# Graph attention: one merged set of inverse roots per graph on GpSimd

## What was changed

In graphs b = 1 to 5, the variance of the output of graph b-1 and that of the input of graph b+2 get their epsilon in one VectorE operation, at the place where the input's stood, and GpSimd makes one set of three operations (power, negation, shift) over both halves, at the place of the input's set. The set of the output in head slot 2 goes away for these graphs. What waited for `p_shift` n+1 now waits for `ln_shift` n+4, for n up to 4. The first and the last graphs keep single sets. The tile `minus_half` is twice as wide.

```diff
@@ -106,7 +106,7 @@
 
 
         ident = sb("ident", [P, P], F32)
-        minus_half = sb("minus_half", [P, T], F32)
+        minus_half = sb("minus_half", [P, 2, T], F32)
         w_sb = sb("w_sb", [P, F], F32)
         a12 = sb("a12", [P, 2, DH], F32)
         wa_prod = sb("wa_prod", [P, 2, F], F32)
@@ -268,6 +268,12 @@
 
         block = ctx.enter_context(nc.Block())
 
+        def out_shift(n):
+
+            if isinstance(n, int) and n >= Bn - 3:
+                return p_shift, n - (Bn - 3) + 1
+            return ln_shift, n + 4
+
         def settle(eng):
 
             eng.sem_inc(waits_met, 1)
@@ -361,7 +367,7 @@
         @block.gpsimd
         def _(pool):
             pool.memset(ident[:, :], 0.0).then_inc(ident_zero, 1)
-            pool.memset(minus_half[:, :], -0.5).then_inc(consts, 1)
+            pool.memset(minus_half[:, :, :], -0.5).then_inc(consts, 1)
             pool.wait_ge(ident_zero, 1)
             pool.affine_select(out=ident[:, :], in_=ident[:, :], compare_op=ALU.not_equal, fill=1.0, base=0,
                                pattern=[[-1, P]], channel_multiplier=1).then_inc(consts, 1)
@@ -376,12 +382,12 @@
             def load_adj(n):
                 pool.dma_start(tiles(adj8[:, :, :]), nodes(graph(adj, n))).then_inc(adj_ld, 16)
 
-            def inverse_roots(n, half, roots, negated, done):
-                pool.tensor_tensor(rs[:, half, :], var[:, half, :], minus_half[:, :], ALU.pow).then_inc(roots, 1)
+            def inverse_roots(n, halves, roots, negated, done):
+                pool.tensor_tensor(rs[:, halves, :], var[:, halves, :], minus_half[:, halves, :], ALU.pow).then_inc(roots, 1)
                 pool.wait_ge(roots, n + 1)
-                pool.tensor_scalar(nrs[:, half, :], rs[:, half, :], -1.0, None, ALU.mult).then_inc(negated, 1)
+                pool.tensor_scalar(nrs[:, halves, :], rs[:, halves, :], -1.0, None, ALU.mult).then_inc(negated, 1)
                 pool.wait_ge(negated, n + 1)
-                pool.tensor_tensor(shift[:, half, :], mv[:, half, :, 0], nrs[:, half, :], ALU.mult).then_inc(done, 1)
+                pool.tensor_tensor(shift[:, halves, :], mv[:, halves, :, 0], nrs[:, halves, :], ALU.mult).then_inc(done, 1)
 
             def gen(b, p, h):
 
@@ -401,7 +407,7 @@
             pool.wait_ge(consts, CONSTS)
             for n in range(2):
                 pool.wait_ge(ln_var, n + 1)
-                inverse_roots(n, n, ln_roots, ln_neg, ln_shift)
+                inverse_roots(n, slice(n, n + 1), ln_roots, ln_neg, ln_shift)
             gen(0, 0, 0)
             gen(0, 0, 1)
 
@@ -424,19 +430,19 @@
                     if h == (2 if post else 5) and ahead:
                         pool.wait_ge(mask_ps, (b + 2) * K)
                         load_adj(b + 2)
-                    if h == 2 and post:
-                        pool.wait_ge(p_var, b)
-                        inverse_roots(b - 1, 1, p_roots, p_neg, p_shift)
+                    if h == 2 and not ahead:
+                        pool.wait_ge(p_var, b - (Bn - 3))
+                        inverse_roots(b - (Bn - 2), slice(1, 2), p_roots, p_neg, p_shift)
                     if h == 3 and ahead:
                         pool.wait_ge(ln_var, b + 3)
                         pool.wait_ge(hT_ps, b + 2)
-                        inverse_roots(b + 2, 0, ln_roots, ln_neg, ln_shift)
+                        inverse_roots(b + 2, slice(0, 2 if post else 1), ln_roots, ln_neg, ln_shift)
                         scale_rows(b + 2)
 
             for b in range(Bn):
                 batch(b, b % 2, b < Bn - 1, b > 0, b < Bn - 2)
-            pool.wait_ge(p_var, Bn)
-            inverse_roots(Bn - 1, 1, p_roots, p_neg, p_shift)
+            pool.wait_ge(p_var, 3)
+            inverse_roots(2, slice(1, 2), p_roots, p_neg, p_shift)
 
 
         @block.tensor
@@ -674,7 +680,7 @@
                 last.then_inc(ln_done, 1)
 
             def unit_out(n, dst, t0=0, t1=T, front=False):
-                act.wait_ge(p_shift, n + 1)
+                act.wait_ge(*out_shift(n))
                 settle(act)
                 act.wait_ge(values_done, (n + 3) * 2 if front else Bn * 2)
                 settle(act)
@@ -786,7 +792,7 @@
                                            mterm_bank(q)[:, c, :], ALU.mult, ALU.add).then_inc(summ_done, 1)
 
 
-            def ln_in(n, source=x_ln, half=0):
+            def ln_in(n, source=x_ln, half=0, both=False):
                 if half:
                     dve.wait_ge(x_second_ld, 16)
                 else:
@@ -801,7 +807,10 @@
                 for t in range(T):
                     v.bn_aggr(mv[:, half, t, :], stats[:, t, :]).then_inc(ln_mv, 1)
                 dve.wait_ge(ln_mv, (n + 1) * T)
-                v.tensor_scalar(var[:, half, :], mv[:, half, :, 1], EPS, None, ALU.add).then_inc(ln_var, 1)
+                halves = slice(0, 2) if both else slice(half, half + 1)
+                if both:
+                    dve.wait_ge(p_mv, (n - 2) * T)
+                v.tensor_scalar(var[:, halves, :], mv[:, halves, :, 1], EPS, None, ALU.add).then_inc(ln_var, 1)
 
             def unit_in_rest():
 
@@ -816,7 +825,7 @@
                                 ALU.mult).then_inc(mask_done, 1)
 
             def unit_out(n, t0, t1):
-                dve.wait_ge(p_shift, n + 1)
+                dve.wait_ge(*out_shift(n))
                 for t in range(t0, t1):
                     v.tensor_scalar(agg[:, t, :], agg[:, t, :], rs[:, 1, t:t + 1], shift[:, 1, t:t + 1], ALU.mult,
                                     ALU.add).then_inc(p_unit_dve, 1)
@@ -913,23 +922,22 @@
                                 rd.rearrange("p t (h a) -> p t h a", a=1).broadcast_to([P, T, h1 - h0, DH]),
                                 ALU.mult).then_inc(p_agg, 1)
 
-            def out_stats(n, pieces=1, between=None):
+            def out_stats(n, pieces=1, alone=True):
                 dve.wait_ge(p_agg, n + pieces)
                 for t in range(T):
                     v.bn_stats(stats2[:, t, :], agg[:, t, :]).then_inc(p_stats, 1)
-                if between:
-                    between()
                 dve.wait_ge(p_stats, (n + 1) * T)
                 settle(dve)
                 dve.wait_ge(ln_shift, 2)
                 settle(dve)
                 if not is_zero(n):
-                    dve.wait_ge(p_shift, n)
+                    dve.wait_ge(*out_shift(n - 1))
                     settle(dve)
                 for t in range(T):
                     v.bn_aggr(mv[:, 1, t, :], stats2[:, t, :]).then_inc(p_mv, 1)
-                dve.wait_ge(p_mv, (n + 1) * T)
-                v.tensor_scalar(var[:, 1, :], mv[:, 1, :, 1], EPS, None, ALU.add).then_inc(p_var, 1)
+                if alone:
+                    dve.wait_ge(p_mv, (n + 1) * T)
+                    v.tensor_scalar(var[:, 1, :], mv[:, 1, :, 1], EPS, None, ALU.add).then_inc(p_var, 1)
 
             def affine(n, z, t=slice(0, T), k=0):
                 if isinstance(n, int) and n == Bn - 1 and t.start:
@@ -1025,12 +1033,12 @@
                         add_up(b - 1, 1 - p)
                     if h == 1 and post:
                         normalise(b - 1)
-                        out_stats(b - 1)
+                        out_stats(b - 1, alone=not ahead)
                     if h == 2:
                         if front:
                             keep_scores(b + 1, 1 - p)
                         if ahead:
-                            ln_in(b + 2)
+                            ln_in(b + 2, both=post)
                     if h == 3 and not post:
                         lower_beta()
                     if h == 4 and front:
```

## The program it belongs to

```python
h = jnp.maximum(_layernorm(x), 0.0)             # x: (8, 1024, 128)
# _L0_gnn_ref, H = 8 heads of 16:
Wh = (x @ W).reshape(Bx, Nx, H, HEAD_DIM)
s1 = jnp.einsum('bnhd,d->bnh', Wh, a1)
s2 = jnp.einsum('bnhd,d->bnh', Wh, a2)
e = s1[:, :, None, :] + s2[:, None, :, :] + edge_emb[edge_types]   # edge_types is adj
e = jnp.where(e > 0, e, 0.2 * e)
e = jnp.where((adj == 0)[..., None], -1e9, e)
alpha = jax.nn.softmax(e, axis=2)
h = jnp.einsum('bijh,bjhd->bihd', alpha, Wh).reshape(Bx, Nx, OUT_F)
mu = jnp.mean(h, axis=-1, keepdims=True)
var = jnp.mean(jnp.square(h - mu), axis=-1, keepdims=True)
hn = (h - mu) * jax.lax.rsqrt(var + LN_EPS) * ln_gamma + ln_beta
out = x_in + jax.nn.elu(hn)                     # x_in: the (8, 1024, 128) input
```

## The kernel as it stood

| | |
|---|---|
| time, median of 3 | 501.29 us (501.2 to 501.7) |
| the profiled execution's own time | 504.45 us |
| its span | 502.5 us |
| DVE (VectorE) busy | 448.4 us, 89% |
| ACT (ScalarE) busy | 430.6 us, 86% |
| PE (TensorE) busy | 419.1 us, 83% |
| POOL (GpSimd) busy | 408.0 us, 81% |
| granted TensorE clock, mean | 0.919 of full |
| POOL power, 16 times | 40.0 us, with 46.2 us idle before it |
| POOL tiles of `g`, 158 times | 330.7 us, 32.8 us idle before them |

### Profiler output for the unedited kernel

The page is one execution under the profiler, slowest core; times in us unless marked ns, Lnnn a source line. Parts: engine busy times, 40 slices in busy tenths (PEclk is TensorE's granted clock), DMA queues, the critical chain, the costliest instruction groups (busy, mean ns, idle before and its releaser), DMA issues.

```text
span 502.5 us, 15984 instructions
## 1 busy us (share of the span) xinstructions
PE 419.1 (83%) x6730; PEld 410.6 (82%) x6730; DVE 448.4 (89%) x701; ACT 430.6 (86%) x497; POOL 408.0 (81%) x234
## 2 busy tenths in 40 slices
PE   7938989989979889788988999889979999598730
PEld 7828979988979789788987989879979999598730
DVE  4286889889899999999999999999899979997895
ACT  2399699899879998999989998999979998999402
POOL 3169999999999599978999599989999896869601
PEclk9778989979999999999999799989988899799965
DMA  7490767508802774137802773137702062110021
GB/s 136 52 376 7 83 254 148 106 6 95 344 25 85 73 255 141 52 56 95 326 28 85 75 261 132 44 57 103 308 1 85 3 254 87 47 41 1 1 85 42
DMA packets 14900, 56.02 MB, mean 111 GB/s; under 512 B 1648, under 2 KB 2544, under 8 KB 10736
## 3 DMA queue, kind: packets, MB, share of 16 engines
q1 hardware_dynamic: 12656, 46.62, 24.7%
q0 software_dynamic: 2176, 8.39, 17.1%
HBM read 75.71 MB, written 4.46 MB: 160 GB/s over the span
## 4 chain that ended last, share of the span: by engine, by line
DVE 35%; PE 18%; issue 18%; ACT 17%; POOL 10%; DVEq 1%; ACTq 0%; POOLq 0%
ACT g L638 16%; DVE g L766 10%; PE acc L539 7%; POOL g L396 6%; DVE sumg L770 6%; PE mps L560 4%; DVE xp L875 3%; POOL rs L380 2%; PE acc L448 2%; DVE stats L919 2%; DVE fps L942 2%; PE fps L526 2%; DVE agg L912 2%; DVE xp L867 1%; POOL xn L411 1%
## 5 line engine op out<-in xcount | busy, mean ns | idle before, releaser
L638 ACT ACTIVATE g<-s1bc,bigs 128x1024 fp8e4<-128x1024 f32 x346 | 364.7, 1143 | 0.0
L396 POOL TENSOR_SCALAR g<-s1bc,bigs 128x1024 uint8<-128x1024 f32 x158 | 330.7, 2093 | 32.8 <-DMA s1bc<-s_rows 13.4
L539 PE MATMUL acc<-xp,g 128*128 128x102 bf16 x4096 | 212.8, 214 | 26.9 <-DVE g L766 15.7
L539 PEld LDWEIGHTS acc<-xp,g 128*128 128x128 fp8e4 x4096 | 206.9, 99 | 29.4 <-issue 28.3
L766 DVE TENSOR_TENSOR g<-g,mask 128x2048 uint32<-128x2048 uint32 x64 | 150.8, 2357 | 23.0 <-POOL g L396 18.6
L560 PE MATMUL mps<-xp,mask 128*128 128x136 bf16 x1536 | 118.6, 237 | 1.9 <-ACT mask L654 1.9
L560 PEld LDWEIGHTS mps<-xp,mask 128*128 128x128 fp8e4 x1536 | 113.4, 99 | 2.2 <-issue 2.2
L380 POOL TENSOR_TENSOR rs<-var,minus_half 128x8 f32<-128x8 f32 x16 | 40.0, 2502 | 46.2 <-DVE var L932 35.1
L770 DVE TENSOR_REDUCE sumg<-acc 128x272 f32<-128x816 f32 x64 | 63.8, 997 | 0.2
L484 PE MATMUL fps<-ident,xn 128*128 128x128 f32 x96 | 21.8, 313 | 10.9 <-DVE x_res L949 10.9
L484 PEld LDWEIGHTS fps<-ident,xn 128*128 128x128 f32 x96 | 17.2, 224 | 11.5 <-issue 11.5
(11 more groups left out here) (80 smaller groups left out, 363.3 us busy)
## 6 DMA issues: line engine op xcount, KB each, us to landing
s1bc<-s_rows SPq DMA_DIRECT2D x32, 1024.0 KB, 6.4
adj<-in_adj_dram POOLq DMA_DIRECT2D x8, 1024.0 KB, 13.8
x_res<-in_x_dram SPq DMA_DIRECT2D x9, 512.0 KB, 3.7
x_ln<-in_x_dram SPq DMA_DIRECT2D x7, 512.0 KB, 6.6
out_dram<-x_res SPq DMA_DIRECT2D x7, 512.0 KB, 2.8
out_dram<-x_res SPq DMA_DIRECT2D x2, 256.0 KB, 2.0
s_rows<-sT SPq DMA_DIRECT2D x8, 32.0 KB, 4.9
w_sb<-in_L_gnn_W_dram SPq DMA_DIRECT2D x1, 64.0 KB, 3.5
```

The lines of the kernel that those rows point to most:

```text
L396: pool.tensor_scalar(gu8[:, h % NG, j, :], s1bc[:, h, :], BIG, bigs2[p][:, j, h:h + 1], ALU.mult, ALU.add).then_inc(gen_pool, 1)
L539: last = nc.tensor.matmul(acc[h % 2][:, t, 0:CP].rearrange("p (a c) -> p a c", a=PARTS), g8[:, h % NG, j, t * P:(t + 1) * P], xp16[p][:, j ...
L638: nc.scalar.activation(g8[:, h % NG, j, :], s1, ACT.Relu, bias=bigs2[p][:, j, h:h + 1], scale=BIG, saturate=False).then_inc(gen_act, 1)
```

## Measured

Change in run time: +0.99%.

The merged kernel takes 507.33 us (505.39 to 509.58, 4 runs) against 501.50 us for the kernel before on the same chip: ratio 1.0099, 95% interval 1.0071 to 1.0127. It is slower by 1%. The profiled execution took 505.86 us, its span is 504.1 us, at a mean granted TensorE clock of 0.919 of full, as before.

The account below looks back on a forecast made before the run. The prediction took VectorE as the nearly full engine, with no slack on GpSimd from the roots on. 5 x (1.4 - 0.2) = 6 us, less about 1.5 absorbed: 501.3 + 4.5 = 505.8 us, range 500.0 to 509.5.

Parts of the forecast that it names:

- the removed set of roots stood in idle time: GpSimd's set at 225.87, with its 3.21 us wait: removing it only makes GpSimd idle longer ahead of the next set.
- the power's cost goes with its elements: GpSimd's merged power, 16 elements per partition in place of 8: about 3.1 us, 1.4 more than 1.67.
- this way has no slack: GpSimd from the roots at 232.75 to tiles ended at 241.68 runs without a gap; VectorE's AND follows at 241.71.
- the term per graph: Five merged graphs: each adds 1.4 us of longer GpSimd power, less 0.2 us of removed VectorE work; 6 us in sum.
- The 1.5 us taken off as absorbed: Part of the 6 us sum, about 1.5 us, expected to vanish where VectorE is not the one waited for.
- the 0.2 us per graph: Gain on VectorE in five graphs from removing one operation of 0.17 us, counted as 0.2 us each.
- The strongest way to the other side: GpSimd's power cost nearly fixed, VectorE keeps its 0.2 us in five graphs: 500.2 us; faster by over 0.2% had chance 0.25.

## Review

### Why the prediction came out right in time, and what it missed

The main cause: the power over 16 elements, and VectorE's long AND beside it, made the way on GpSimd from the start of the power to the end of the row scaling longer, and VectorE, the fullest engine, has no slack behind it. A hold is what happens where the AND comes first: the GpSimd instruction beside it takes some 2 us more; where no hold lengthens it, its time is called free. Summed over the five graphs in which the sets are merged, the way grew from 30.15 to 37.36 us. It reached VectorE in two forms. In the three graphs with a hold, VectorE waited 2.4 to 2.5 us for GpSimd's tiles, 7.4 us in sum, where the kernel before had two such waits, 2.5 us in sum. In the two others it waited for nothing, but its next AND ran into the later row scaling and took 3.15 and 3.16 us, where 2.31 to 2.40 were usual. From the AND beside the power to the third AND, VectorE took 53.76 us in five graphs in place of 48.61: 5.15 more, of the 5.8 us between the medians; the two profiled executions as a whole are 1.6 us apart.

With two small VectorE operations put between variance and AND, no power of these graphs is held in either kernel. The way on GpSimd is then 27.29 us merged and 23.23 before, so 4.1 us of the 7.2 are the wider set and 3.1 the holds. By VectorE's time 4.05 of the 5.15 us are the wider set. In time, the order that ends the holds took 1.6% off the merged kernel and 0.8% off the kernel before; by that, most of the 1% is holds. How much is due to each stays open.

The forecast was 505.8 us, in a range from 500.0 to 509.5, and slower as the likeliest. Measured were 507.33 us, 1.0% over the kernel before (0.7 to 1.3%). Point by point:

- That the removed set of roots stood in idle time was right for graphs 2 to 4. After the change GpSimd waits about 7.3 us ahead of the power at one place, where it had waited 3.2 and 1.7 us at two. It was wrong for graphs 1 and 5. There the output's power was held (2.92 and 3.68 us for 1.67), GpSimd came 0.18 us late to the input's, that power was held too (3.64 and 3.63), and so was the row scaling (4.03 and 3.94 for 1.90). Merging freed graph 1: 5.46 us for the way in place of 8.24. The forecast had no such gain.
- That the power's cost goes with its elements was right: 1.67 us for 8, 2.94 for 16, so 1.27 more, where 1.4 had been estimated from the negation's 0.69 us. That negation was itself held: it ran up to the end of the AND, and free it takes 0.24 to 0.27 us. So behind the longer power the negation is shorter, and the way on GpSimd grows by 0.88 us in a graph without holds, not by 1.27 or 1.4.
- That this way has no slack was right where it becomes longer. The forecast read it from an AND at 241.71 us that follows tiles ended at 241.68; that AND waited for nothing, as VectorE's own small operation before it (241.47, 0.26 us) ended just then too. In the kernel before with only the input's power made twice as wide and nothing moved, the time rose by 0.91% (0.61 to 1.20%), the whole loss. But in graphs without holds the loss does not come as late tiles, as the forecast had it: it comes as the AND that the row scaling lengthens.
- The step that failed is the term per graph, 1.4 us in all five. The way on GpSimd did not grow by a constant: it changed by -2.8, +4.3, +0.9, +4.3 and +0.6 us. That the sum came near the measured time is in part luck: a gain and the larger losses offset one another, and holds were no part of the forecast. The trace before had shown the cause: powers of 3.63 to 3.69 us beside others of 1.67, and row scalings of 1.90 and 4.03.
- The 1.5 us taken off as absorbed had no number behind it, and no run measures such a term. Nor is the 0.2 us per graph shown that the removed VectorE operation was to give: without holds and with eight powers the merged kernel took 496.27 us and the kernel before 498.26, with overlapping intervals.
- The strongest way to the other side was that a nearly fixed cost of the power brings 500.2 us. That way fails as well. The merged kernel with eight powers in place of 16 (the output of five graphs scaled by other roots) took 506.98 us, 0.82% over the kernel before. A hold had moved on to the next instruction: the held power ended earlier, and the row scaling then fell just behind the next AND (3.94 us for 1.90). With VectorE's order unchanged the time fell only with a subtraction in place of the power, to 0.91% under the kernel before; the set was then through ahead of that AND.

On the holds themselves: when GpSimd's power started 0.04 to 0.18 us behind the AND, it took 2.0 to 2.1 us more, the length of the AND being 2.29 us; 0.9 us behind, it took 1.25 more. When it started 0.12 or 0.13 us ahead, it took its free 1.67 or 2.94. Within 10 ns both happened, with 2.2 us more where it was held. The Trainium skill, on the page SBUF — State Buffer, section "Who interferes with whom", says that a VectorE instruction with two inputs in SBUF contends with a GpSimd instruction that reads SBUF. The trace agrees: the AND reads two tiles of SBUF, and the 5.10 us stand against 2.94. The Trainium skill, on the same page, section "SBUF: two separate sides", says that whichever starts first has the shared pair of ports for its whole instruction and the other fully blocks. The trace agrees for an AND that is first, and nearly for the row scaling (236.04 to 237.94 us): an AND that started at 236.93 took 3.15 us, 0.86 over its 2.29, of an overlap of 1.01. It does not agree for the power: ANDs that started 0.12 us behind a power of 2.94 us took 2.28 us and not over 5.

What stays open: why the merged kernel met the AND first in graphs 2 and 4, and not in 1 and 3. All four power starts lie within 10 ns of the AND's, and the kernel before, with the same 10 ns, was free in 2, 3 and 4. Each pattern of holds is that of one profiled execution, and executions of one kernel lie up to 7 us apart; whether the pattern differs between them was not shown. The granted TensorE clock does not explain the times: the merged kernel took 509.58 us at 0.935 of full and 508.79 at 0.896.

### What to carry to other kernels

When GpSimd lies on a path without slack, look at the longest and shortest instance of each of its small instructions, not at the mean: here 1.67 and 3.7 us for the same power were the sign that a VectorE instruction beside it held it up. A hold looks like busy time in a profile and not like a wait. Do the same for VectorE's long instructions beside GpSimd's, here ANDs of 2.31 and 3.15 us. Price a merge by the time from release to the last result that is waited for. And where one VectorE result releases both GpSimd and VectorE's own next long instruction, try work that has to be done anyway between the two: 0.12 us of lead went with 1.6% here.

### What was not expected of the hardware

- A GpSimd power costs by the element: 0.22 us for a subtraction over 16 elements per partition, 1.67 us for a power over 8, 2.94 us over 16, so by the two sizes an estimate of 0.16 us for each element and 0.4 us fixed.
- Less than the trace can print decides over 2.2 us. Power and AND at 232.47 and 232.48 us gave 2.94 us for the power, both at 174.03 gave 5.10. But in the kernel before a power and an AND both at 225.87 gave the free 1.67, and in the one with the wide power 283.64 and 283.65 gave the held 3.83.
- An AND can be lengthened by GpSimd too: 3.11 to 3.24 us in place of 2.31 to 2.40 where it started about 0.9 us behind a row scaling of 1.90 us. Beside a power that was ahead it kept its 2.28 to 2.36.
- Two VectorE reductions of 8 elements, 0.22 us together, behind the variance did not move the start of the next AND (0.26 us after the start of the variance, as without them). Two VectorE operations of 0.19 and 0.28 us did, to 0.38 us. Why the first did not is not shown.
- A shorter instruction in a chain can leave its end where it was: with the power 1.3 us shorter the way from its start to the end of the row scaling in graph 2 went from 8.86 to 8.39 us only, as the row scaling was then held.
